# Order of the four score products in a round of an attention, over three rotating pairs of PSUM banks

### What is the reference?

```python
def _L1_conv_ref(x, W_qkv, b_qkv, W_out, b_out):
    xf = jnp.transpose(x.reshape(B, C, N), (0, 2, 1))          # N = 1024 positions
    qkv = (xf @ W_qkv + b_qkv).reshape(B, N, N_HEADS, 3 * D_K)
    q, k, v = jnp.split(qkv, 3, axis=-1)
    attn = jnp.einsum('bihd,bjhd->bijh', q, k) * SCALE
    attn = jax.nn.softmax(attn, axis=2)
    res = jnp.einsum('bijh,bjhd->bihd', attn, v).reshape(B, N, N_HEADS * D_K)
    res = res @ W_out + b_out + xf
    return jnp.transpose(res, (0, 2, 1)).reshape(B, C, H, W)
```

### What does the change do?

The order of TensorE's work in a round goes from across, along, across, along to across, along, along, across. The rotation of the pairs and all waits that guard them follow from the new order. The functions of the other engines are as before, as they find their banks through `along_pair`, `turn_pair` and `across_pair`.

```diff
--- before.py
+++ after.py
@@ -233,7 +233,7 @@
             if x < AHEAD_MAX:
                 return (x + turned(x)) % 2
             s = x - AHEAD_MAX
-            return (4 * (s // 2) + 2 * (s % 2) + turned(x)) % 3
+            return (4 * (s // 2) + s % 2 + turned(x - x % 2)) % 3
 
         def turn_pair(n):
 
@@ -242,7 +242,7 @@
 
         def across_pair(s):
 
-            return (4 * (s // 2) + 2 * (s % 2) + turned(s + AHEAD_MAX) - 1) % 3
+            return (4 * (s // 2) + 3 * (s % 2) + turned(s - s % 2 + AHEAD_MAX) - 1) % 3
 
         block = ctx.enter_context(nc.Block())
 
@@ -1053,11 +1053,13 @@
                 elif x < 2:
                     pass
                 elif turning(x):
-                    pe.wait_ge(mx_ready, x)
-                elif x == AHEAD_MAX:
-                    pe.wait_ge(mx_ready, x - 1)
-                else:
                     pe.wait_ge(pr_ready, x - AHEAD_MAX)
+                elif turning(x - 1):
+                    pe.wait_ge(m_lo, turned(x))
+                elif x % 2 == 0:
+                    pe.wait_ge(mx_ready, x - (x == AHEAD_MAX))
+                elif x > AHEAD_MAX + 1:
+                    pe.wait_ge(pr_ready, x - AHEAD_MAX - 1)
                 for hf in range(2):
                     last = pe.matmul(bank(2 * along_pair(x) + hf), QS[n % HEADS3][0:ROWS, P * it:P * (it + 1)],
                                      KS[n % HEADS3][0:ROWS, HALF * hf:HALF * (hf + 1)], start=True, stop=True)
@@ -1066,10 +1068,7 @@
             def turn(n):
 
                 pe.wait_ge(mx_ready, NK * (n + 1))
-                if n < G - 1:
-                    pe.wait_ge(mx_ready, TURN + NK * n - 1)
-                else:
-                    pe.wait_ge(pr_ready, TURN + NK * n - AHEAD_MAX - 2)
+                pe.wait_ge(mx_ready, min(TURN + NK * n - 1, SLOTS))
                 pe.transpose(bank(2 * turn_pair(n))[0:NK, 0:P], amax[n % HEADS3][:, :], ident[:, :]).then_inc(tr_ready, 1)
 
             def across(s):
@@ -1078,16 +1077,14 @@
                 if kt == 0:
                     pe.wait_ge(m_in, 32 * (n + 1))
                 x = s + AHEAD_MAX
-                if turning(x):
+                if s % 2 == 1:
                     pe.wait_ge(pr_ready, s)
-                elif turning(x - 1):
-                    pe.wait_ge(m_lo, turned(x))
-                elif s == 0:
-                    pe.wait_ge(mx_ready, AHEAD_MAX)
-                elif s > 1 and x - 1 <= SLOTS:
-                    pe.wait_ge(mx_ready, x - 1)
-                elif s > 1:
+                elif x <= SLOTS:
+                    pe.wait_ge(mx_ready, x if turning(x) or s == 0 else x - 1)
+                else:
                     pe.wait_ge(pr_ready, s - 2)
+                    if x == TURN + NK * (G - 1) + 4:
+                        pe.wait_ge(m_lo, G)
                 for hf in range(2):
                     last = pe.matmul(bank(2 * across_pair(s) + hf), KS[n % HEADS3][0:ROWS + 2, P * kt:P * (kt + 1)],
                                      QS[n % HEADS3][0:ROWS + 2, HALF * hf:HALF * (hf + 1)], start=True, stop=True)
@@ -1127,14 +1124,16 @@
             pe.wait_ge(vv_saved, 2 * NK)
             pe.wait_ge(ones_ready, 1 + HEADS3)
             for r in range(SLOTS // 2 + 2):
-                for s in (2 * r, 2 * r + 1):
-                    x = s + AHEAD_MAX
-                    if turning(x):
-                        turn(turned(x) - 1)
-                    if s < SLOTS:
-                        across(s)
-                    if x < SLOTS:
-                        along(x)
+                s, x = 2 * r, 2 * r + AHEAD_MAX
+                if turning(x):
+                    turn(turned(x) - 1)
+                if s < SLOTS:
+                    across(s)
+                if x < SLOTS:
+                    along(x)
+                    along(x + 1)
+                if s < SLOTS:
+                    across(s + 1)
                 if 0 < r <= SLOTS // 2:
                     weigh(2 * r - 2)
                     weigh(2 * r - 1)
```

### What does the profiler show before the change?

The page is one execution under the profiler, slowest core; times in us unless marked ns, Lnnn a source line. Parts: engine busy times, 40 slices in busy tenths (PEclk is TensorE's granted clock), DMA queues, the critical chain, the costliest instruction groups (busy, mean ns, idle before and its releaser), DMA issues.

```text
span 1347.4 us, 24764 instructions
## 1 busy us (share of the span) xinstructions
PE 1246.8 (93%) x10364; PEld 488.4 (36%) x10364; DVE 803.2 (60%) x954; ACT 808.8 (60%) x899; POOL 694.1 (52%) x363
## 2 busy tenths in 40 slices
PE   4159999999999999999999999879999899999998
PEld 2132222222222222222222222644444555555554
DVE  6876666666666666666666665741001577777773
ACT  3278777777777777777777777333221255454552
POOL 4076666666666666666666665330000046565664
PEclk9579999999999999999999999989999999999999
DMA  2151101110110111011011100000002612222212
GB/s 72 40 151 33 33 1 33 33 30 4 33 33 1 33 32 33 2 32 33 2 31 33 33 1 1 1 1 0 0 0 92 228 26 56 70 66 58 58 33 75
DMA packets 21842, 51.40 MB, mean 38 GB/s; under 512 B 5394, under 2 KB 10258, under 8 KB 21572
## 3 DMA queue, kind: packets, MB, share of 16 engines
q1 hardware_dynamic: 19424, 43.53, 12.0%
q10 hardware_dynamic: 2308, 6.30, 1.8%
HBM read 36.63 MB, written 10.95 MB: 35 GB/s over the span
## 4 chain that ended last, share of the span: by engine, by line
PE 86%; ACT 6%; DVE 4%; POOL 2%; issue 1%; DMA 1%; ACTq 0%; SPq 0%; POOLq 0%; DVEq 0%
PE ps L895 33%; PE ps L904 18%; PE ps L886 5%; PE ps L1103 5%; ACT big L591 4%; PE ps L1001 4%; PE ps L1011 4%; PE ps L1062 4%; PE ps L1092 3%; DVE big L639 2%; PE ps L1113 2%; PE ps L1030 2%; POOL big L397 1%; PE ps L1040 1%; PE ps L988 1%; PE ps L1154 1%
## 5 line engine op out<-in xcount | busy, mean ns | idle before, releaser
L895 PE MATMUL ps<-big,w 64*64 64x512 f32 x4096 | 483.4, 588 | 0.0
L506 ACT ACTIVATE big<-ps 128x1024 f32<-128x1024 f32 x256 | 262.0, 1023 | 179.1 <-PE ps L895 179.1
L693 DVE TENSOR_SCALAR big<-big 128x1024 f32<-128x1024 f32 x256 | 177.8, 694 | 263.8 <-POOL big L412 263.8
L687 DVE TENSOR_TENSOR big<-qpad,ps 128x1024 f32<-128x1024 f32 x256 | 310.9, 1214 | 7.4 <-ACT ps L485 5.4
L412 POOL TENSOR_TENSOR big<-qpad 128x1024 f32<-128x1024 f32 x128 | 244.5, 1910 | 132.7 <-PE ps L895 69.5
L412 POOL TENSOR_TENSOR big<-qpad,V 128x1024 f32<-128x1024 f32 x128 | 244.4, 1909 | 129.8 <-PE ps L895 73.6
L506 ACT ACTIVATE big<-ps,vec 128x1024 f32<-128x1024 f32 x256 | 283.9, 1109 | 0.0
L904 PE MATMUL ps<-big,w3s 128*32 128x512 f32 x2048 | 246.3, 598 | 1.3 <-ACT big L506 1.3
L895 PEld LDWEIGHTS ps<-big,w 64*64 64x64 f32 x4096 | 146.4, 133 | 206.0 <-issue 112.6
L437 POOL TENSOR_TENSOR big<-big 128x1024 f32<-128x1024 f32 x32 | 76.3, 2383 | 233.2 <-ACT big L591 188.3
L763 DVE TENSOR_REDUCE amax<-ps 128x1 f32<-128x1024 f32 x128 | 154.9, 1210 | 53.9 <-PE ps L1062 51.9
(11 more groups left out here) (146 smaller groups left out, 989.1 us busy)
## 6 DMA issues: line engine op xcount, KB each, us to landing
raw<-s_f SPq DMA_DIRECT2D x32, 512.0 KB, 6.1
h1l<-k_d SPq DMA_DIRECT2D x33, 128.0 KB, 3.6
h1h<-q_d ACTq DMA_DIRECT2D x33, 128.0 KB, 4.2
X<-in_x SPq DMA_DIRECT2D x2, 1024.0 KB, 6.6
q_d<-XN SPq DMA_DIRECT2D x4, 512.0 KB, 3.6
k_d<-XN SPq DMA_DIRECT2D x4, 512.0 KB, 4.1
q_d<-big SPq DMA_DIRECT2D x4, 512.0 KB, 3.9
k_d<-big SPq DMA_DIRECT2D x4, 512.0 KB, 5.2
```

The costliest lines, as they stand in the source:

```text
L506: act.activation(h2[m % H2RING], z2[m % ZRING], ACT.Relu, bias=v("cb2") if m % 2 else 0.0).then_inc(h2_ready, 1)
L687: dve.tensor_tensor(h1[m % HRING].rearrange("p (y a b) -> p y a b", y=2, b=W), u.unsqueeze(2).to_broadcast(shape), b[:, :, HALF // W * hf: ...
L693: dve.tensor_scalar(h1[m % HRING], h1[m % HRING], 0.0, None, ALU.max).then_inc(h1_ready, 1)
L895: last = pe.matmul(z2[m % ZRING][CH * y:CH * (y + 1), HALF * x:HALF * (x + 1)], w2[CH * x:CH * (x + 1), :], h1[m % HRING][CH * x:CH * (x + ...
```

### What were the times without the change?

| what | value |
|---|---|
| median of three runs | 1349.95 us (1347.9 to 1352.03) |
| the profiled execution, its own time | 1349.23 us |
| the profiled execution, its span | 1347.4 us |
| TensorE (PE) busy | 1246.8 us, 93% of the span |
| share of PE in the chain that ended last | 86% |
| along, L1062; across, L1092; weigh, L1103: their shares of that chain | 4%; 3%; 5% |
| exponential, ACT L591 | 128 of 128x1024, 1024 ns each on average |
| maximum, DVE L763 | 128 of 128x1024, 1210 ns each on average |

### What did the forecast say?

The prediction took TensorE as the bound where the change acts. It expected nothing from the 57 full rounds and 7.7 plus 0.9, together 8.6 us, from the tail, giving 1358.5 us, range 1354 to 1363.5, with chance 0.87 for slower.

### What happened to the run time?

Change in run time: +0.81%.

The kernel with the new order takes 1360.1 us (median of six runs, 1359.22 to 1362.57) against 1350.05 us before (six runs, 1347.4 to 1352.03). The ratio is 1.0081, 95% interval [1.0065, 1.0097]: slower by 10.9 us as the ratio has it (8.8 to 13.1), 10.05 us as the medians have it. The profiled execution took 1362.5 us, its span is 1360.7 us.

What follows compares the result with a forecast made beforehand.

Steps and rivals of the forecast that it cites:

- Six rounds of the tail: Last seven rounds, first six: second across waits for the first's exponential, rounds stay at 3.93 us; 23.6 - 15.85 = 7.7 us lost.
- The seventh round: Last round, up to GpSimd's last addition: it begins 3.7 us after the round's start instead of 2.81, another 0.9 us lost.
- The wait of 0.17 us in the rounds with four products: TensorE's fourth product waits for the exponential of the round's first product; both ends stay, so the wait stays 0.17 us.
- The way to no loss: Full rounds: earlier second maximum frees the 0.17 us wait, 57 x 0.17 = 9.7 us, about 1349 us; no change had chance 0.09.
- For the 57 rounds with all four products I expect nothing: Rounds with both acrosses and both alongs: TensorE stays the bound at 3.93 us a round, so no time change.
- the sum about VectorE: Full rounds: second maximum's scores come about 0.8 us earlier, its banks are needed about half a microsecond earlier; VectorE shouldn't bound.

### Why the time rose by 10.9 us, and where the prediction was right or wrong

**Main cause.** In the last seven rounds there are acrosses alone, but the rotation of the bank pairs still counts four uses a round. With across first and fourth, both acrosses of such a round fall into the same pair, and the second waits for the first one's exponential. A round of the tail grew from 2.56 to 3.94 us, and from the last full rounds to GpSimd's last addition the profile lost 9.18 us. With the banks of these seven rounds put back alone, the kernel was 2.0 us (0.5 to 3.4) above the kernel before, where the whole change is 10.9 us (8.8 to 13.1) above it; with the old order and that one wait added, it was 8.8 us (6.9 to 10.8) above it. The cause is shown from both sides.

**Six rounds of the tail, forecast to lose 7.7 us because the second across waits for the first one's exponential: right.** Six rounds took 23.65 us instead of 15.85, 7.80 more.

**The seventh round, forecast 0.9 us: the mechanism was right, the term too small.** The forecast let GpSimd's last addition begin when the last exponential ends. It began 4.19 us after the start of the round and not 3.7, so 1.38 us were lost. The exponential ended 3.63 us in; the addition then waited for the `sums` matmul of that round (0.61 us from 1339.70), which frees the buffer that it writes. With a round of 2.56 us that wait was just over in time (`sums` ended at 1327.05, the exponential at 1327.12); with one of 3.94 us it is the later of the two. The trace before already showed this in the full rounds, where the addition waited for `sums` as well and began 4.18 us behind the round's start (1210.24 against 1206.06).

**The wait of 0.17 us in the rounds with four products, forecast to stay: right.** The fourth product starts 1.84 us behind the first before and after, and a head took 15.76 us without the long issues, before 15.77. The way to no loss that the prediction named, that the second maximum, coming earlier, makes this wait vanish, did not occur: the first product and the taker of its banks are the same two places in the round.

**"For the 57 rounds with all four products I expect nothing": wrong, by 2 to 3 us.** The profile lost 2.94 us there, and with the tail's banks put back the kernel stayed 2.0 us (0.5 to 3.4) above the one before. Two things had been left out. In the first rounds VectorE is still behind with its maxima, and TensorE waits for them: an along for 0.49 us, and the across that follows a turn (the transpose of a head's maxima), which starts 0.59 us behind it instead of 0.03; the sum about VectorE was made for a round in the middle of the loop. The other is ScalarE's own queue: the second across, and with it the second exponential and the issue of the next queries behind it, come about 0.9 us later in the round, while the next exponential comes at the same time as ever. Each of the first five issues took 2.10 to 2.86 us instead of 1.30 and held that exponential back; from the sixth on they came as late, took 1.30 us, and nothing was lost, so it takes the late start and the long issue together. With the old order and the loads issued that late, the first five took 1.78 to 2.27 us too and the time rose by 2.4 us (0.7 to 4.3). How the loss divides between the two parts: with the tail's banks put back, leaving out the query loads as well lowered the traced loss in the loop from 2.19 to 0.64 us. The measured ratio did not fall (1.0018 against 1.0015, each uncertain by about 0.0014 and 0.001), but all these runs scatter with TensorE's mean granted clock (the kernel before had a mean span of 1347.35 us in four runs at 0.975, of 1350.95 us in two at 0.971). At equal clock, an estimate from the spans and clocks of the runs, the distance to the kernel before falls from 3.0 us (2.4 to 3.5) to 0.8 us (0.3 to 1.4). So most of what the loop lost is the long issues; that the rest is VectorE's maxima is read from the traces alone, where all of it lies ahead of the third turn.

**The sum.** 8.6 us were forecast for the tail and 9.18 were traced there; with the 2.94 us traced in the loop that is 12.1 us, where the times give 10.9 us (8.8 to 13.1). The median of 1360.1 us lies within the range of 1354 to 1363.5 us because the term left out is smaller than its width, not because the rounds with four products were judged rightly.

On the issue of DMAs, the Trainium skill says on its page "Perfetto Trace Analysis", section "DMA Instruction — HWDGE (DVE, Sync)", that the profiled window of such an instruction holds the wait for the generator of descriptors, its use and the push of a semaphore, and not the movement of the data. The traces agree: before, a single one of these loads took 0.35 to 0.44 us to issue and landed 3.1 to 5.3 us after its issue. Why only the first five grow, and only when they start later in the round, is open.

### What carries over to other kernels?

A rotation of buffers that is right for the full round has to be followed through the rounds in which one of the users is gone: there, the distance between two uses of a buffer is what the order leaves of it, and a wait that costs 0.17 us in a full round costs 1.11 us in an empty one. When a forecast says that a wait stays where it is, look also at the instructions that move on the other engines' queues, above all at DMAs issued behind compute: their slack is the gap up to that engine's next compute instruction (here 1.69 us, of which the later start took 0.9), and it shrinks when the instruction ahead of them comes later in the round.

### What did the runs show of the hardware that was not expected?

In the loop, three loads of 128 KB issued in a row from one queue took 1.24 to 1.32 us to issue, or 1.77 to 2.86 us, and which of the two depended on the moment in the round and on the head: the loads for the first five heads of the loop were long in all four kernels that issue them 0.9 to 1.1 us later, and none was long in the two traces with the early issue (before, and before with the tail's wait added). It showed on SyncE's queue (1.96 to 2.34 us) with ScalarE's free of loads.
